# Four graph attention layers on one core: another order of the tiles, and the sum of a tile ahead of the next tile's scores

## The chip, the cores and the metric

The kernel runs on one core of one Trainium2 chip. The metric is the device time of one execution in microseconds (us). Three executions of the kernel before took 2141.3 to 2156.52 us, median 2147.66.

## What is computed

4096 nodes with 256 features go through four graph layers. Each layer normalises every node's row, applies relu, and adds to the row the result of an attention over the node's neighbours, which a 4096 x 4096 matrix of 0 and 1 names (a node has about nine, itself among them). Cut to what matters:

```
h = relu(layernorm(x));  x = x + layer0(h, adj)     # 4 heads, leaky relu 0.2, elu at the end
h = relu(layernorm(x));  x = x + layer1(h, adj)     # 1 head, result h @ W + att @ h
h = relu(layernorm(x));  x = x + layer2(h, adj)     # 4 heads, weights and biases
h = relu(layernorm(x));  x = x + layer3(h, adj)     # 4 heads, q, k, v
# layers 0 to 2: e[i,j] = leaky_relu(s_i + s_j), att = softmax over the neighbours j of i
# layer 3:       e[i,j] = q_i . k_j / 8,         att = softmax over the neighbours j of i
```

## The kernel before

The first 284 us look at the matrix: it is read once, each node's neighbours are listed, and the nodes are sorted by their number of neighbours into 32 tiles of 128 nodes. Tile t has room for `KS[t]` neighbours a node, from 23 in tile 0 (the heaviest) down to 3 in tile 31; all tiles together have 276. The change does not touch this part.

Then come the four layers, one after the other. A layer walks the 32 tiles in `ORDER`, the same in all layers; below, "position" is the place in that order, from 0, and k is a tile's `KS`. Before the change the order is three light tiles (31, 29, 27), then heavy and light ones in turn (0, 26, 1, 25, ... 11, 15), then 12, 14, 13, 28, 30. Their k are 3, 5, 5, 23, 6, 14, 6, 13, 6, 12, ... 8, 9, 8, 9, 5, 4.

For a tile, the engines do this:

- GpSimd (POOL) issues k indirect DMAs (`gp_gather`, L739). Each brings one neighbour's row of the layer's table to all 128 nodes, into a ring of 26000 floats a partition. SyncE loads the tile's own rows as row k + 1 (`sp_own`). Both wait until ring space is free: `L.after` names the number of tiles that must have been summed, at least position - 3, so at most four tiles are in flight. In layer 3, whose rows are twice as wide, it is position - 2 at some places. GpSimd also sends each finished tile of layer 3 to its place in the output (`gp_home`, L746).
- VectorE computes the scores (`vec_scores`, L1230 to L1234; in layer 3 `vec_dots`, L1245 to L1251), all in `vec_ahead`, which in layer 0 also keeps the neighbours' ranks and in layer 1 counts mutual neighbours (L1281, L1283).
- ScalarE takes the exponentials head by head (`act_exp`, L910).
- VectorE normalises them (`vec_normal`, L1258 and L1266), weighs the k + 1 rows (`vec_weigh`, L1313), sums them (`vec_sum`, L1329; the semaphore `agg` then frees ring space), adds the result to x (`vec_finish`, L1362; in layer 0 L1358 and L1360, with the elu's exponential from ScalarE, `act_below`, L918 and L920), and takes the statistics for the next layer norm (`vec_stats`, L1010 to L1015). In layer 0 it also adds the tile's projection for layer 1, three tiles late (`vec_apart`, L1369).
- ScalarE finishes the layer norm (`act_scale`, L848 to L853; `act_hidden`, relu, L866), TensorE transposes and projects the rows for the next layer (`pe_hidden`, `pe_project`), and ScalarE carries the transposed rows (`act_turned`, L875) and the result (`act_row`, L887 to L893) out and stores the latter in the next layer's table. A layer's gathers wait until all 32 tiles of its table are stored.
- In layer 3 the weighing is shared: ScalarE weighs three rows (`act_spare`, L930), VectorE the others (L1320), and the sum has two or more steps (L1338, L1341).

The engines run their own programs, written out by hand; semaphores hold them together. On VectorE a layer's loop is: weigh tile n, scores of tile n + 1, sum tile n, finish and statistics of n, normalise n + 1. In layer 0 the last two change places. On ScalarE it is: exponentials of n + 1, (layer 0: the elu's exponential of n,) layer norm and relu of n, the row of n - 1, the transposed rows of n.

Of the kernel before, what the change touches and what calls it, by code (L numbers as in the profile page):

```python
# [16 lines left out]
T = N // P  # L17
# [4 lines left out]
DEEP = 5  # L22
PAST = 1e30
KS = (23, 14, 13, 12, 12, 11, 11, 10, 10, 10, 9, 9, 9, 9, 8, 8, 8, 8, 8, 7, 7, 7, 7, 6, 6, 6, 6, 5, 5, 5, 4, 3)
ORDER = (31, 29, 27) + sum(((n, 26 - n) for n in range(12)), ()) + (12, 14, 13, 28, 30)
PAY = 2 * D + 8 + SLOTS
FLOATS = 26000
LEAD = 4
# [421 lines left out]
class Sparse:  # L450
# [178 lines left out]
    def sp_sorted(self, e):  # L629
# [5 lines left out]
            self.sp_dma(e, self.vals[:, 8 * g:8 * g + 8, :], pay[:, 8 * g:8 * g + 8, 2 * D + 8:PAY], self.vals_in[g])  # L635
        for n in range(LEAD):
            self.sp_own(e, LAYERS[0], n)
        for g in (7, 6, 0, 5, 1, 4, 2, 3):
            self.sp_dma(e, self.xs[:, 4 * g:4 * g + 4, :], pay[:, 4 * g:4 * g + 4, 0:D], self.xs_in[g])
        e.wait_ge(self.lists, 1)  # L640
        self.sp_dma(e, self.tab_d[1][0:N, :].rearrange("(t p) d -> p t d", p=P)[:, :, D + 2:D + 2 + SLOTS // 2],
# [299 lines left out]
    def act_layer(self, e, L):  # L941
        l = L.n + 1
# [6 lines left out]
        for n in range(T):  # L949
            if l == 4:  # L950
                self.act_spare(e, n)
                if n + 1 < T:
                    self.act_exp(e, L, n + 1)
                if n + 2 < T:
                    self.act_query(e, n + 2)
                continue
            if n + 1 < T:
                self.act_exp(e, L, n + 1)
            if l == 1:
                self.act_below(e, n)  # L960
            self.act_scale(e, l, n)
            self.act_hidden(e, l, n)
            if n:
                self.act_row(e, l, n - 1)
            self.act_turned(e, l, n)
# [416 lines left out]
    def vec_layer(self, e, L):  # L1382
        l = L.n + 1
# [6 lines left out]
        self.vec_ahead(e, L, 0)  # L1390
        self.vec_normal(e, L, 0)
        for n in range(T):
            self.vec_weigh(e, L, n)
            if n + 1 < T:
                self.vec_ahead(e, L, n + 1)
            self.vec_sum(e, L, n)
            if L.n:
                self.vec_finish(e, L, n)
                if l < 4:
                    self.vec_stats(e, l, n)  # L1400
            if n + 1 < T:
                self.vec_normal(e, L, n + 1)
            if L.n == 0:
                if n > 2:
                    self.vec_apart(e, n - 3)
                self.vec_finish(e, L, n)
                self.vec_stats(e, l, n)
            if L.n < 2 and n == T // 2:
                self.vec_weights(e, LAYERS[L.n + 2])
        if l == 1:  # L1410
# [239 lines left out]
```

## Time and profile before

| | |
|---|---|
| median of 3 runs | 2147.66 us (2141.3 to 2156.52) |
| the profiled execution | 2155.57 us, its span 2153.7 us |
| VectorE (DVE) busy | 1493.6 us, 69% |
| GpSimd (POOL) busy | 1117.2 us, 52% |
| ScalarE (ACT) busy | 645.4 us, 30% |
| TensorE (PE) busy | 529.0 us, 25% |
| the four layers | from 284.5 us to the end |

All rows are from the profiled execution, whose own time is 2155.57 us. A share over the whole span says little here, as five stages follow each other: a stage is read by its own window, and in it the waits of the engine that is busiest. A row in order of time has start, length, engine, line, operation, what it writes and reads with its shape, and in square brackets how long the engine was idle before it and what ended that. "issue" and "remote" there mean that the profile shows no instruction of an engine that ended the wait.

### The profile page before, as it was taken

How to read it: one execution, taken by the hardware profiler on the slowest of the kernel's cores; microseconds unless marked ns; L12 is line 12 of the kernel's file. 1: busy time of each engine (PE TensorE's matmuls, PEld its weight loads, DVE VectorE, ACT ScalarE, POOL GpSimd, SP SyncE). 2: the span in 40 equal slices, each digit the busy share in tenths (PEclk: the TensorE clock that was granted, in tenths of full speed). 3: DMA queues.
4: the chain of work that ended last, by engine and by line, in shares of the span. 5: the costliest groups of instructions: out<-in, count | busy, mean ns of one | idle time of the engine just before them, and what ended most of it. 6: DMA issues, size and time to landing. Idle time of an engine off the chain costs nothing.

```text
span 2153.7 us, 11407 instructions
## 1 busy us (share of the span) xinstructions
PE 529.0 (25%) x2092; PEld 267.8 (12%) x2092; DVE 1493.6 (69%) x2390; ACT 645.4 (30%) x2067; POOL 1117.2 (52%) x1201
## 2 busy tenths in 40 slices
PE   3555201122222212323223315254343000000000
PEld 2433100011111101111111102121111000000000
DVE  3778635678888656679776557486674596788777
ACT  5777111233233201112112213132233222233233
POOL 0000467476665276576662764575542575565762
PEclk9975555555555555555555556566667555555555
DMA  9998495344443254344432543354333675665761
GB/s 359 387 385 296 130 234 120 79 119 106 106 118 96 78 121 125 91 128 114 107 109 59 130 108 111 108 144 115 112 110 124 163 226 177 177 195 168 225 193 47
DMA packets 171383, 328.56 MB, mean 153 GB/s; under 512 B 40094, under 2 KB 83111, under 8 KB 171304
## 3 DMA queue, kind: packets, MB, share of 16 engines
q0 software_dynamic: 65920, 197.88, 34.1%
q1 hardware_dynamic: 82600, 104.48, 14.8%
q10 hardware_dynamic: 22784, 25.40, 3.4%
q14 instruction: 60, 0.49, 0.1%
q8 instruction: 19, 0.31, 0.1%
HBM read 288.94 MB, written 38.72 MB: 152 GB/s over the span
## 4 chain that ended last, share of the span: by engine, by line
DVE 42%; issue 30%; another core or an unknown queue 13%; ACT 5%; POOL 4%; DMA 2%; PE 2%; ACTq 1%; SPq 0%; DVEq 0%; POOLq 0%
DVE s_y L1329 14%; DVE s_sc L1247 4%; DVE s_ring L1245 4%; DVE s_ring L1313 3%; DVE s_y L1341 3%; POOL s_ring L739 2%; DVE ps L1338 1%; DVE s_xs L1362 1%; POOL s_pay L728 1%; ACT s_pr L910 1%; DVE s_stat L1010 1%; DMA s_adj<-in_adj_dram 1%; DVE s_sc L1232 1%; DVE ps L1266 1%
## 5 line engine op out<-in xcount | busy, mean ns | idle before, releaser
L739 POOL DMA_INDIRECT s_ring<-s_tab,s_idx x1104 | 1049.5, 951 | 753.6 <-issue 363.7
L1329 DVE TENSOR_REDUCE s_y<-s_ring 128x256 f32<-128x2304 f32 (+4 forms) x96 | 429.3, 4472 | 0.1
L1313 DVE TENSOR_TENSOR s_ring<-s_ring,ps 128x2304 f32<-128x2304 f32 (+4 forms) x96 | 260.9, 2717 | 16.1 <-DVE ps L1266 7.8
L910 ACT ACTIVATE s_pr<-s_sc,s_least 128x9 f32<-128x9 f32 (+12 forms) x416 | 124.0, 301 | 333.2 <-issue 187.0
L1258 DVE RECIPROCAL s_total<-s_total 128x4 f32<-128x4 f32 (+1 forms) x128 | 21.8, 170 | 226.2 <-ACT s_pr L910 104.3
L1509 PE MATMUL ps<-s_wx,s_hT 128*128 128x258 f32 (+1 forms) x256 | 134.8, 682 | 139.7 <-issue 82.0
L1501 PE MATMUL ps<-s_wx,s_hT 128*128 128x512 f32 x128 | 111.8, 1025 | 218.2 <-ACT s_hT L875 118.3
L728 POOL DMA_INDIRECT s_pay<-s_pay_t,s_rank_i x32 | 31.3, 979 | 241.6 <-DVE s_rank_i L1108 232.1
L930 ACT ACTIVATE s_ring<-s_ring,s_pr 128x64 f32<-128x64 f32 x384 | 98.7, 335 | 152.1 <-issue 97.3
L785 ACT ACTIVATE s_a<-s_adj 128x4096 fp8e4<-128x4096 int32 x32 | 115.4, 3606 | 16.0 <-DMA s_adj<-in_adj_dram 16.0
L848 ACT ACTIVATE s_stat<-s_stat 128x1 f32<-128x1 f32 x96 | 28.1, 293 | 293.6 <-issue 157.8
L1245 DVE TENSOR_TENSOR s_ring<-s_ring,ps 128x2304 f32<-128x2304 f32 (+12 forms) x32 | 86.9, 2715 | 30.6 <-DMA s_ring<-s_tab,s_idx 30.6
L1481 PE MATMUL ps<-s_ident,s_tb 128*128 128x128 f32 x64 | 22.0, 447 | 347.8 <-issue 170.4
L1481 PE MATMUL ps<-s_ident,s_hb 128*128 128x128 f32 x128 | 38.5, 397 | 274.9 <-issue 199.2
L1509 PEld LDWEIGHTS ps<-s_wx,s_hT 128*128 128x128 f32 x256 | 75.1, 324 | 177.8 <-issue 93.9
L1247 DVE TENSOR_REDUCE s_sc<-s_ring 128x36 f32<-128x2304 f32 (+12 forms) x32 | 87.0, 2720 | 1.1
L1230 DVE SCALAR_TENSOR_TENSOR s_sc<-s_ring 128x36 f32<-128x36 f32 (+9 forms) x96 | 17.6, 183 | 100.4 <-DMA s_ring<-s_tab,s_idx 83.1
L910 ACT ACTIVATION_READ_ACCUMULATOR s_pr<-s_sc,s_least 128x1 f32 x416 | 78.5, 189 | 21.6 <-issue 21.5
L875 ACT ACTIVATE s_hT<-ps 128x256 f32<-128x256 f32 x96 | 36.8, 383 | 150.0 <-remote 67.4
L1470 PE MATMUL ps<-s_wx,s_hT 128*128 128x264 f32 x128 | 67.4, 681 | 19.7 <-ACT s_pay_t L839 19.0
L1501 PEld LDWEIGHTS ps<-s_wx,s_hT 128*128 128x128 f32 x128 | 35.3, 304 | 258.1 <-issue 135.2
L892 ACT ACTIVATE s_tb<-ps 128x256 f32<-128x256 f32 x32 | 12.1, 379 | 181.3 <-remote 118.2
(170 smaller groups left out, 1249.8 us busy)
## 6 DMA issues: line engine op xcount, KB each, us to landing
s_adj<-in_adj_dram SPq DMA_DIRECT2D x32, 2048.0 KB, 16.6
s_ring<-s_tab,s_idx POOLq DMA_INDIRECT x1104
s_tab<-s_tb ACTq DMA_DIRECT2D x32, 256.0 KB
s_ring<-s_tab SPq DMA_DIRECT2D x32, 256.0 KB
s_ring<-s_pay SPq DMA_DIRECT2D x32, 132.0 KB
s_tab<-s_tb ACTq DMA_DIRECT2D x32, 132.0 KB
s_ring<-s_tab SPq DMA_DIRECT2D x32, 132.0 KB
s_tab<-s_pay_t ACTq DMA_DIRECT2D x16, 260.0 KB, 6.9
```

The costliest lines, as they stand in the source:

```text
L739: e.indirect_dma_start(g[:, k, 0:L.row], None, self.tab_d[L.n], bass.IndirectOffsetOnAxis(ap=self.idx[:, t, k:k + 1], axis=0)).then_inc(se ...
L785: e.activation(self.a8[:, q % 2], self.adj[:, r], ACT.Copy, saturate=False).then_inc(self.conv)
L910: m = e.activation(p[:, :, h], s[:, :, h], ACT.Exp, bias=self.least[:, j, h:h + 1], scale=-1.0, accum_out=self.total[:, j, h:h + 1])
L930: m = e.activation(v, v, ACT.Copy, scale=p[:, k, h:h + 1])
L1245: e.tensor_tensor(keys, keys, wide(self.bank(self.told_bank(n), 0, D), 1, k + 1), ALU.mult).then_inc(self.v)
L1247: e.tensor_reduce(s, keys.rearrange("p k (h d) -> p k h d", h=4), AX, ALU.add).then_inc(self.v)
L1313: e.tensor_tensor(g, g, wide(p, 3, L.hd), ALU.mult).then_inc(self.weighed)
L1329: e.tensor_reduce(y, g[:, :, 0:D].rearrange("p k d -> p d k"), AX, ALU.add).then_inc(self.agg)
L1341: e.tensor_reduce(y, over(self.product(0, b - SPARED + 1)), AX, ALU.add).then_inc(self.agg if b == k else self.v)
L1470: x = e.matmul(self.bank(7, 0, cols), self.hT[:, t % 2, k, :], self.wx[0][:, k, 0:cols], start=(k == 0), stop=(k == 1))
L1501: e.matmul(o, self.hT[:, j, k, :], wx[:, k, D:3 * D], start=(k == 0), stop=False)
L1509: x = e.matmul(o[:, 0:cols], self.hT[:, j, k, :], wx[:, k, 0:cols], start=(k == 0), stop=(k == 1 and l == 1))
```

## The change

It has four parts.

1. `ORDER` is another one. The k by position are now 5, 4, 5, 6, 5, 7, 7, 6, 7, 12, 6, 6, 7, 10, 3 (positions 0 to 14), 23 (tile 0, position 15), then 8, 13, 8, 12, 8, 9, 8, 14, 11, 11, 8, 10, 10, 9, 9, 9. Where a tile lies in the ring and what its gathers wait for follow from the order; the bound of position - 3 stays, and layer 3 has position - 2 at positions 16 to 18 and 24 to 26 (before at 5, 6 and 22).
2. In layers 0 to 2 VectorE sums tile n before it computes the scores of tile n + 1. In all layers the scores of the last tile come behind the statistics of the tile ahead of it (in layer 3, behind its finish).
3. In layer 0, what was a special place for finish and statistics goes: they come ahead of the normalising of n + 1 as in the other layers, with `vec_apart` ahead of them. On ScalarE the exponentials of n + 1 come behind the elu's exponential of n; for the last tile they come behind the relu of the tile ahead.
4. SyncE loads the x of tiles 0 to 3 (group 0) seventh in place of third.

```diff
@@ -22,7 +22,7 @@
 DEEP = 5
 PAST = 1e30
 KS = (23, 14, 13, 12, 12, 11, 11, 10, 10, 10, 9, 9, 9, 9, 8, 8, 8, 8, 8, 7, 7, 7, 7, 6, 6, 6, 6, 5, 5, 5, 4, 3)
-ORDER = (31, 29, 27) + sum(((n, 26 - n) for n in range(12)), ()) + (12, 14, 13, 28, 30)
+ORDER = (29, 30, 27, 24, 28, 20, 22, 23, 21, 4, 25, 26, 19, 9, 31, 0, 15, 2, 17, 3, 18, 12, 14, 1, 5, 6, 16, 8, 7, 10, 13, 11)
 PAY = 2 * D + 8 + SLOTS
 FLOATS = 26000
 LEAD = 4
@@ -635,7 +635,7 @@
             self.sp_dma(e, self.vals[:, 8 * g:8 * g + 8, :], pay[:, 8 * g:8 * g + 8, 2 * D + 8:PAY], self.vals_in[g])
         for n in range(LEAD):
             self.sp_own(e, LAYERS[0], n)
-        for g in (7, 6, 0, 5, 1, 4, 2, 3):
+        for g in (7, 6, 5, 1, 4, 2, 0, 3):
             self.sp_dma(e, self.xs[:, 4 * g:4 * g + 4, :], pay[:, 4 * g:4 * g + 4, 0:D], self.xs_in[g])
         e.wait_ge(self.lists, 1)
         self.sp_dma(e, self.tab_d[1][0:N, :].rearrange("(t p) d -> p t d", p=P)[:, :, D + 2:D + 2 + SLOTS // 2],
@@ -954,12 +954,14 @@
                 if n + 2 < T:
                     self.act_query(e, n + 2)
                 continue
-            if n + 1 < T:
-                self.act_exp(e, L, n + 1)
             if l == 1:
                 self.act_below(e, n)
+            if n + 2 < T:
+                self.act_exp(e, L, n + 1)
             self.act_scale(e, l, n)
             self.act_hidden(e, l, n)
+            if n + 2 == T:
+                self.act_exp(e, L, n + 1)
             if n:
                 self.act_row(e, l, n - 1)
             self.act_turned(e, l, n)
@@ -1390,21 +1392,22 @@
         self.vec_ahead(e, L, 0)
         self.vec_normal(e, L, 0)
         for n in range(T):
+            last = n + 2 >= T
             self.vec_weigh(e, L, n)
-            if n + 1 < T:
+            if L.n == 3 and not last:
                 self.vec_ahead(e, L, n + 1)
             self.vec_sum(e, L, n)
-            if L.n:
-                self.vec_finish(e, L, n)
-                if l < 4:
-                    self.vec_stats(e, l, n)
+            if L.n < 3 and not last:
+                self.vec_ahead(e, L, n + 1)
+            if L.n == 0 and n > 2:
+                self.vec_apart(e, n - 3)
+            self.vec_finish(e, L, n)
+            if l < 4:
+                self.vec_stats(e, l, n)
+            if n + 2 == T:
+                self.vec_ahead(e, L, n + 1)
             if n + 1 < T:
                 self.vec_normal(e, L, n + 1)
-            if L.n == 0:
-                if n > 2:
-                    self.vec_apart(e, n - 3)
-                self.vec_finish(e, L, n)
-                self.vec_stats(e, l, n)
             if L.n < 2 and n == T // 2:
                 self.vec_weights(e, LAYERS[L.n + 2])
         if l == 1:
```

GpSimd at the start of layer 1: the gathers (rows of 270 floats) by tile, the first of a tile that has something to wait for with its semaphores (`s_agg` is the count of summed tiles). Before:

```order

```

and now:

```order

```

Four tiles can be gathered with no sum waited for: 36 gathers before, 20 now; the 23 gathers of tile 0 were among the first.

VectorE in layer 2, around the second and third tile. Before (the lines are those of the kernel before: L1313 weighs, L1230 to L1234 are the scores, L1329 sums):

```order

```

and now (every line number is two higher, since two lines were added above: L1315 weighs, L1331 sums, L1232 to L1236 are the scores):

```order

```

The sum now follows the weighing at once, the next tile's three score operations stand between it and the addition to x (L1362 before, L1364 now).

ScalarE in layer 0, around the second tile. Before (L910 the exponentials of the next tile, L918 and L920 the elu's):

```order

```

and now:

```order

```

The elu's two operations moved ahead of the next tile's exponentials.

## Rows read from the trace of the kernel before

**Rows 1.** windows, the four layers: stretch and length in us, then busy us by engine.

```profile
284.50:732.80 448.30, 88.77 (x192) 46.84 (x192) 328.59 (x464) 126.51 (x512) 262.44 (x277) 0.50 0.46 113
732.80:1169.90 437.10, 127.67 (x258) 62.80 (x258) 307.67 (x427) 78.13 (x256) 262.67 (x276) 0.50 0.41 109
1169.90:1651.70 481.80, 187.88 (x384) 74.54 (x384) 296.05 (x352) 122.17 (x481) 262.15 (x276) 0.63 0.41 113
1651.70:2153.70 502.00, 0.00 (x0) 0.00 (x0) 380.30 (x370) 153.14 (x672) 293.97 (x308) 0.50 0.60 178
```

**Rows 2.** groups of POOL over the four layers, and one row in order of time.

```profile
L739 POOL DMA_INDIRECT s_ring<-s_tab,s_idx x1104 | 1049.5, 951 | 753.6 <-issue 363.7 <-DVE s_y L1329 167.3 <-DMA s_tab<-s_tb 76.7
...
777.47 0.95 POOL L739 DMA_INDIRECT s_ring<-s_tab,s_idx  x1 [0.30 <-issue]
```

**Rows 3.** VectorE in order of time: scores and dots that waited for gathers.

```profile
336.21 0.33 DVE L1230 SCALAR_TENSOR_TENSOR s_sc<-s_ring 128x96 f32<-128x96 f32 x1 [17.31 <-issue]
...
783.62 0.19 DVE L1230 SCALAR_TENSOR_TENSOR s_sc<-s_ring 128x24 f32<-128x24 f32 x1 [24.44 <-DMA s_ring<-s_tab,s_idx]
...
1183.11 0.18 DVE L1230 SCALAR_TENSOR_TENSOR s_sc<-s_ring 128x24 f32<-128x24 f32 x1 [3.09 <-DMA s_ring<-s_tab,s_idx]
...
1220.62 0.26 DVE L1230 SCALAR_TENSOR_TENSOR s_sc<-s_ring 128x96 f32<-128x96 f32 x1 [24.84 <-DMA s_ring<-s_tab,s_idx]
...
1703.92 6.55 DVE L1245 TENSOR_TENSOR s_ring<-s_ring,ps 128x6144 f32<-128x6144 f32 x1 [5.03 <-DMA s_ring<-s_tab,s_idx]
```

**Rows 4.** order of time, layer 2: ScalarE, VectorE and POOL in one slow stretch.

```profile
1383.62 0.38 ACT L892 ACTIVATE s_tb<-ps 128x256 f32<-128x256 f32 x1 [23.72 <-remote]
...
1391.41 0.18 DVE L1258 RECIPROCAL s_total<-s_total 128x4 f32<-128x4 f32 x1 [20.86 <-ACT s_pr L910]
...
1398.77 1.01 POOL L739 DMA_INDIRECT s_ring<-s_tab,s_idx  x1 [15.00 <-DVE s_y L1329]
```

**Rows 5.** groups of VectorE in layers 0, 1, 2 and 3, in turn; last the idle.

```profile
L1358 DVE SCALAR_TENSOR_TENSOR s_xs<-s_y,s_xs 128x256 f32<-128x256 f32 x32 | 13.7, 427 | 24.2 <-ACT s_em L920 14.6 <-issue 9.6
L1258 DVE RECIPROCAL s_total<-s_total 128x4 f32<-128x4 f32 x32 | 5.7, 178 | 52.1 <-remote 46.7 <-issue 2.6 <-ACT s_pr L910 2.2
...
L1313 DVE TENSOR_TENSOR s_ring<-s_ring,ps 128x2304 f32<-128x2304 f32 (+12 forms) x32 | 87.1, 2721 | 13.8 <-DVE ps L1266 7.8 <-issue 3.5 <-remote 1.9
L1283 DVE TENSOR_REDUCE s_hits<-s_met 128x8 f32<-128x192 bf16 (+12 forms) x32 | 11.8, 369 | 21.4 <-remote 18.3 <-DVE s_met L1281 2.1 <-issue 0.3
...
L1258 DVE RECIPROCAL s_total<-s_total 128x4 f32<-128x4 f32 x32 | 5.5, 172 | 125.9 <-ACT s_pr L910 100.2 <-issue 22.4 <-remote 3.3
...
L1338 DVE TENSOR_REDUCE ps<-s_ring 128x256 f32<-128x768 f32 x32 | 33.1, 1033 | 43.7 <-remote 31.9 <-issue 9.6 <-ACT s_ring L930 2.3
L1258 DVE RECIPROCAL s_total<-s_total 128x4 f32<-128x4 f32 x32 | 5.7, 178 | 46.1 <-issue 22.9 <-remote 22.4
```

**Rows 6.** order of time, layer 2: a quiet tile on VectorE, its softmax on ScalarE.

```profile
1560.30 0.44 DVE L1362 TENSOR_TENSOR s_xs<-s_xs,s_y 128x256 f32<-128x256 f32 x1
...
1570.08 0.43 DVE L1362 TENSOR_TENSOR s_xs<-s_xs,s_y 128x256 f32<-128x256 f32 x1
...
1571.29 0.17 DVE L1258 RECIPROCAL s_total<-s_total 128x4 f32<-128x4 f32 x1
...
1565.42 0.31 ACT L910 ACTIVATE s_pr<-s_sc,s_least 128x9 f32<-128x9 f32 x1 [0.37 <-issue]
...
1566.51 0.19 ACT L910 ACTIVATION_READ_ACCUMULATOR s_pr<-s_sc,s_least 128x1 f32 x1
```

**Rows 7.** groups of VectorE in layer 2 by shape: summing, weighing 10 rows.

```profile
L1329 DVE TENSOR_REDUCE s_y<-s_ring 128x256 f32<-128x2560 f32 x4 | 18.9, 4730 | 0.0
...
L1313 DVE TENSOR_TENSOR s_ring<-s_ring,ps 128x2560 f32<-128x2560 f32 x4 | 11.3, 2820 | 0.1
```

**Rows 8.** waits of the gather queue, and the last tile of layer 3 in time.

```profile
POOL s_ring L739 <- DVE s_y L1329: 167.3, 21, 17.2
...
2141.86 1.04 DVE L1338 TENSOR_REDUCE ps<-s_ring 128x256 f32<-128x768 f32 x1 [2.29 <-ACT s_ring L930]
```

## Prediction

> **What bounds the kernel now.** I read the layers' windows first, then each layer's waits of VectorE, then the order in time around the longest of them. The four graph layers take 448.3, 437.1, 481.8 and 502.0 us of the 2153.7 us span [rows 1]; the 284.5 us before them are not touched by the change. No engine fills a layer: VectorE is busy 328.6, 307.7, 296.1 and 380.3 us, and the gather queue has a floor of its own. One gather takes 0.95 us and the next starts 0.30 us later [rows 2], so 276 gathers a layer cost at least 276 x 1.25 = 345 us. A layer of 440 us is above both; what is lost lies in VectorE's waits, and they are of two kinds.
>
> The first is one hole at the heaviest tile. Tile 0 has 23 gathers (28.75 us) and stands fourth, behind three tiles of 3, 5 and 5. VectorE has then nothing else to do and waits 17.31, 24.44, 24.84 and 5.03 us in the four layers [rows 3]. The wait stands between weighing tile 27 and summing it, so the sum of tile 27 waits too. In layer 1 the last gather of tile 0 had been issued at 778.42 [rows 2] and VectorE went on at 783.62 [rows 3]: 5.2 us from the last issue to its use.
>
> The second kind comes back every few tiles after gathers have run without a pause for some time: signals between engines (and an engine's own) then arrive late. In layer 2 ScalarE sat 23.72 us over the row of a finished projection, and VectorE 20.86 us over the softmax that ScalarE owed it; the gather queue then paused 15.00 us because VectorE was late [rows 4], and after the pause the engines are quick again. I call this a slow stretch. The waits that hold most of them are, by layer, 52.1 (softmax), 21.4 + 25.4, 125.9 (softmax), and 46.1 + 43.7 us [rows 5]. Going through the order in time I count five, four, five and about ten of them (of the twelve waits of layer 2 one row stands here), so one costs about 10, 12, 25 and 9 us. What sets them off I can't see; that they end with a pause of the gathers I can.
>
> Between slow stretches VectorE alone sets the pace. In layer 2 a tile of 10 rows takes 1570.08 - 1560.30 = 9.78 us [rows 6]: 2.82 to weigh, 4.73 to sum [rows 7], 2.2 for the rest. That is 2.2 + 0.755 us a row, where a tile with k gathers has k + 1 rows, against 1.25 k for its gathers. A light tile (k = 6) is 7.5 us on both; a heavy one (k = 10) is 10.5 on VectorE and 12.5 in the queue.
>
> **The change part by part.**
> *Tile 0 at position 15.* Its gathers may start when position 11 is summed (four tiles in flight, as before). They need 28.75 us and 5.2 more until use: 34. VectorE meanwhile has positions 12 to 14 with k = 7, 10, 3: 8 + 11 + 4 = 23 rows x 0.755 + 3 x 2.2 = 24 us. So about 10 us of wait are left. Bounds: none, if a slow stretch of VectorE covers it; 25 as before, if the queue comes to it late. I take 10 for layers 0 to 2: 66.6 - 30 = **36.6 us won**. In layer 3 the hole was only 5.0; VectorE does 12 us a tile there (380.3/32), and I take no difference, with bounds of 15 us either way, since tile 0 and the tiles behind it fill the ring there and hold the queue two ahead in place of three.
>
> *Start of a layer.* The first tile has 5 gathers where it had 3: 2 x 1.25 = 2.5 us later in each of four layers, **10 lost**. The wait of 3.09 us before the third tile of layer 2 [rows 3] (one like it in layer 1) goes, as the second and third tiles are now 4 and 5 gathers behind a first one of 6 rows: **6 won**.
>
> *Sum ahead of scores.* No instruction is added or dropped. Cost on VectorE: the scores of the next tile (0.7 us in layer 2) now come behind the sum, and the softmax on ScalarE has less to hide under. It took from 1565.42 to 1566.70 [rows 6], 1.28 us for four heads; before, the sum of 4.73 us lay over it. Now adding to x, statistics and the negated mean lie over it: from 1570.08 to the normalising step at 1571.29 that is 1.21 us [rows 6]. So 0.1 us a tile is open in layer 2, nothing in layer 1 (one head, and two more operations behind the scores), nothing in layer 0, where adding x takes two operations and one for the projected part comes first: 3 us in sum, which I leave at 0. If that cover is gone the whole 1.3 us show in each of 30 tiles, 39 us a layer; I see no reason for it in quiet stretches, and in slow ones ScalarE comes back late from TensorE's signals in either order. What is gained: in layer 0 VectorE waited 24.2 us in sum for ScalarE's exponential before adding x [rows 5]; 1.3 us of scores and projected part now lie ahead of that. Bounds 0 and 24; most of it stands in slow stretches, which 1.3 us do not cover, so I take a quarter: **6 won**. On ScalarE in layer 0 the softmax is now queued behind that exponential (0.9 us), with the layer norm and the row's store behind it; all of these have a tile's time.
>
> *Gathers released sooner.* The sum frees ring space about 0.7 to 1.3 us sooner a tile, by the scores that stood ahead of it. The queue waited 21 times for a sum [rows 8]. Where VectorE sets the pace this only lengthens the queue's next pause: 0, with 27 us (21 x 1.3) as the other bound.
>
> *The last tile.* For tile 31 in the order the scores come behind the statistics and the softmax behind ScalarE's relu: 1.3 us open in layers 0 and 2, 0.5 in layer 1. In layer 3 the last tile's dots no longer cover ScalarE's share of the weighing: the last tile of before, which had none either, waited 2.29 us for it [rows 8]; with the softmax, some 3.5 us. **7 lost.** The last tiles are heavier (9 gathers for 4), which costs nothing as long as VectorE is behind the queue.
>
> *SyncE.* The load of x for tiles 0 to 3 goes behind two others; its first use moves from position 3 to 15. Nothing.
>
> *Slow stretches.* The holes that go were 66 us in which the gathers ran and VectorE did nothing, and the first slow stretch of each layer came later than the others (only after tiles 31, 29, 27, 0 and 26). With that time worked instead, part of it is lost again. Nothing to one more in each of layers 0 to 2 (10 + 12 + 25 = 47) are the bounds; I take a third, **16 lost**, about one of layer 1's or 0's.
>
> The Trainium skill, "Perfetto Trace Analysis", section Optimization Strategy, says that a kernel with several regimes can gain from interleaving them. The old order does that, the new one takes it apart, and the rule speaks against it; worked out from rows it is the third rival below.
>
> Sum: -36.6 + 10 - 6 - 6 + 7 + 16 = **-16 us**. Against the profiled execution's own 2155.6 us that is 2140. That execution lies 7.9 us over the median of 2147.7, within the runs' 2141.3 to 2156.5; against the median I forecast **2132 us**, 0.7% less. A measurement of this kernel can tell about 1% from no change, so most of the forecast's own range (2110 to 2150) is hardly to be told from none.
>
> **Rivals.**
> 1. *Slow stretches eat it all.* The gathers run longer without a pause, as VectorE no longer falls behind at tile 0, and each layer has one slow stretch more, at the prices above: 10 + 12 + 25 + 9 = 56 us. -32 (the sum without its last term) + 56 = +24: **2172 us**, 1.1% slower. It decides once the added stretches cost over 32 us, as those of layers 1 and 2 alone do (37). For it: they follow long runs of gathers. Against: the order puts light tiles first, where VectorE sets the pace and the queue has to pause.
> 2. *Slow stretches go away.* In the light third (positions 0 to 14, 96 gathers) the queue pauses at each tile, and one stretch less occurs in each layer: -32 - 56 = **2060 us**. Against it: the pauses are 1 to 2 us a tile, and the pause that ended a stretch was 15 [rows 4].
> 3. *Regimes taken apart.* The last 17 positions hold 180 gathers, 225 us, and VectorE's work on their 197 rows is 17 x 2.2 + 197 x 0.755 = 186 us. If VectorE catches up there it waits for gathers, up to 39 us a layer; a quarter of that, 10 a layer, eats the gain: **2148 us**, no change. Against: with its slow stretches VectorE is behind nearly everywhere.
> 4. *The earlier release counts.* The 27 us above come on top, partly: 25 more, **2107 us**.
>
> **How the numbers follow.** Forecast 0.44 (of it 0.14 faster by over 1%, 0.28 within, 0.02 slower), rival 1 0.20, rival 2 0.16, rival 3 0.10, rival 4 0.10. Faster 0.14 + 0.16 + 0.10 = 0.40; same 0.28 + 0.10 = 0.38; slower 0.22. The range reaches to rival 2 below and to rival 1 above: 2066 to 2176.
>
> **What would show it.** Right: no wait over 12 us for gathers at tile 0 in layers 0 to 2; softmax waits on VectorE of about the old sums by layer; first gather of a layer to first scores 2.5 us longer. Wrong: softmax waits in quiet stretches of a microsecond in every tile; VectorE waiting for gathers through the last third; or softmax waits in layer 2 well off 126 us, either way, which no step of the sum could then hold.

## The result, and the profile after

The changed kernel takes 2161.23 us (median of 23 runs), the kernel before 2147.39 (23 runs); the ratio is 1.0074, 95% interval 1.0053 to 1.0096. It is slower by 0.7%, where 0.7% faster was forecast. The time lies within the range given, and within the 1% that was called hard to tell from no change; more runs tell it. The profiled execution took 2178.38 us (span 2176.6), 17 us over its median, as that of before was 8 over its own, so the two profiles lie 23 us apart and the medians 14.

The layers' windows of the changed kernel (columns as in [rows 1]; setup ends at 285.9):

```profile
285.90:758.70 472.80, 88.82 (x192) 46.83 (x192) 334.39 (x465) 124.09 (x512) 261.96 (x276) 0.50 0.43 107
758.70:1196.50 437.80, 127.45 (x258) 62.87 (x258) 311.17 (x427) 78.37 (x256) 262.70 (x276) 0.50 0.41 109
1196.50:1682.60 486.10, 186.73 (x384) 74.32 (x384) 300.62 (x352) 121.55 (x481) 261.49 (x277) 0.63 0.41 112
1682.60:2176.60 494.00, 0.00 (x0) 0.00 (x0) 380.19 (x370) 152.67 (x672) 294.08 (x308) 0.50 0.60 181
```

Against [rows 1] layer 0 is 24.5 us longer, layer 1 0.7, layer 2 4.3, and layer 3 8 shorter. VectorE's busy time rose by 5.8, 3.5 and 4.6 us in layers 0 to 2, 14 us in sum, though it has the same instructions. Now VectorE's groups in layers 0 (three rows), 1 (two) and 2 (two), with the idle last; every line number is two higher than in [rows 5]:

```profile
L1360 DVE SCALAR_TENSOR_TENSOR s_xs<-s_y,s_xs 128x256 f32<-128x256 f32 x32 | 13.6, 424 | 30.9 <-ACT s_em L920 18.7 <-issue 12.2
L1232 DVE SCALAR_TENSOR_TENSOR s_sc<-s_ring 128x36 f32<-128x36 f32 (+12 forms) x32 | 6.4, 200 | 9.2 <-DMA s_ring<-s_tab,s_idx 8.1
L1260 DVE RECIPROCAL s_total<-s_total 128x4 f32<-128x4 f32 x32 | 5.5, 173 | 81.5 <-remote 78.4 <-ACT s_pr L910 1.8 <-issue 1.2
...
L1268 DVE TENSOR_TENSOR ps<-s_pr,s_total 128x9 f32<-128x9 f32 (+12 forms) x32 | 5.7, 177 | 32.7 <-remote 20.9 <-issue 10.1 <-DVE s_total L1260 1.1
L1232 DVE SCALAR_TENSOR_TENSOR s_sc<-s_ring 128x9 f32<-128x9 f32 (+12 forms) x32 | 5.5, 170 | 12.7 <-DMA s_ring<-s_tab,s_idx 11.7
...
L1232 DVE SCALAR_TENSOR_TENSOR s_sc<-s_ring 128x36 f32<-128x36 f32 (+12 forms) x32 | 6.4, 199 | 12.5 <-DMA s_ring<-s_tab,s_idx 11.5
L1260 DVE RECIPROCAL s_total<-s_total 128x4 f32<-128x4 f32 x32 | 5.7, 178 | 152.7 <-ACT s_pr L910 91.6 <-remote 42.7 <-issue 17.7
```

The scores (L1232) no longer wait for gathers at tile 0: the holes of 17.31, 24.44 and 24.84 us [rows 3] are gone, and what is left, 9.2, 12.7 and 12.5 us, is nearly all the wait before a layer's first tile. But in layer 0 the softmax wait grew from 52.1 to 81.5 us and that for the elu from 24.2 to 30.9, and in layer 2 the softmax wait grew from 125.9 to 152.7 [rows 5]. In layer 1 that of L1268 grew to 32.7 from

```profile
L1266 DVE TENSOR_TENSOR ps<-s_pr,s_total 128x9 f32<-128x9 f32 (+12 forms) x32 | 5.7, 177 | 25.4 <-remote 15.1 <-issue 8.0 <-DVE s_total L1258 1.5
```

VectorE's idle time (a window less its busy time) went from 119.7 to 138.4, from 129.4 to 126.6 and from 185.8 to 185.5 us in the three layers. What tile 0 gave back went into other waits, most of it into late signals.

One late signal of layer 0, from the order in time of ScalarE and VectorE:

```profile
596.80 0.20 ACT L910 ACTIVATION_READ_ACCUMULATOR s_pr<-s_sc,s_least 128x1 f32 x1 [0.39 <-issue]
598.20 0.29 ACT L848 ACTIVATE s_stat<-s_stat 128x1 f32<-128x1 f32 x1 [1.20 <-issue]
608.02 0.20 ACT L850 ACTIVATE s_stat<-s_stat 128x1 f32<-128x1 f32 x1 [9.53 <-remote]
...
597.79 0.15 DVE L1017 TENSOR_SCALAR s_stat<-s_stat 128x1 f32<-128x1 f32 x1
606.63 0.18 DVE L1260 RECIPROCAL s_total<-s_total 128x4 f32<-128x4 f32 x1 [8.69 <-remote]
```

ScalarE had finished the softmax at 597.00 and VectorE began to use it at 606.63, 9.6 us later; the trace has the update of the semaphore between them at 606.61. ScalarE's next step waited 9.53 us for ScalarE's own result of 598.49. Neither engine was busy. In the kernel before, two late softmaxes of layer 0, one after the other, looked like this:

```profile
392.39 0.20 ACT L910 ACTIVATION_READ_ACCUMULATOR s_pr<-s_sc,s_least 128x1 f32 x1 [1.09 <-issue]
...
379.18 0.18 DVE L1258 RECIPROCAL s_total<-s_total 128x4 f32<-128x4 f32 x1 [9.57 <-remote]
...
388.34 7.00 DVE L1329 TENSOR_REDUCE s_y<-s_ring 128x256 f32<-128x3840 f32 x1
398.81 0.18 DVE L1258 RECIPROCAL s_total<-s_total 128x4 f32<-128x4 f32 x1 [3.47 <-remote]
```

The second softmax ended at 392.59 and was used 6.2 us later, but VectorE was in the sum until 395.34 and lost 3.47 us. Of the first one's delay the sum covered nothing: it had ended before ScalarE was done, and VectorE lost 9.57 us. With the new code the sum is done before the scores are even computed, and from the scores to the normalising VectorE has about 2 us of work.

The Trainium skill, "Perfetto Trace Analysis", section The 4-stage abstract model, lists the update of the semaphore as a stage after the execution. In this trace the time goes there: the update comes 9.6 us after the end of the instruction that it tells of, and lies in no instruction's duration.

After a spell the queue stands still for longer than before. GpSimd in layer 2, after 57 gathers without a pause (tile 0's among them), a pause of 3.6 us and 8 more, where the longest such wait before was 17.2 [rows 8]:

```profile
1409.34 0.95 POOL L739 DMA_INDIRECT s_ring<-s_tab,s_idx  x1 [0.30 <-issue]
1438.31 0.94 POOL L739 DMA_INDIRECT s_ring<-s_tab,s_idx  x1 [28.02 <-DVE s_y L1331]
```

### The profile page after: what moved, and what is told of

Same layout as the page of the kernel before. It is cut to its first block, busy times and chain, and to the rows that moved or that the text cites. A ratio compares the mean times of both kernels' runs of the same rounds, so it can differ in the third digit from the quotient of the medians.

```text
span 2176.6 us, 11377 instructions
## 1 busy us (share of the span) xinstructions
PE 528.6 (24%) x2092; PEld 268.2 (12%) x2092; DVE 1507.0 (69%) x2390; ACT 642.1 (30%) x2067; POOL 1116.0 (51%) x1201
## 4 chain that ended last, share of the span: by engine, by line
DVE 42%; issue 21%; another core or an unknown queue 18%; ACT 10%; PE 4%; DMA 2%; ACTq 1%; SPq 1%; POOL 0%; DVEq 0%; POOLq 0%
DVE s_y L1331 10%; DVE s_ring L1315 8%; DVE s_sc L1249 4%; DVE s_ring L1247 4%; DVE s_y L1343 3%; ACT s_a L785 2%; PE ps L1473 2%; ACT s_pr L910 2%; DMA s_adj<-in_adj_dram 2%; DVE ps L1340 2%; DVE s_xs L1364 1%; DVE ps L1268 1%; DVE s_stat L1012 1%; DVE s_stat L1015 1%
## 5 line engine op out<-in xcount | busy, mean ns | idle before, releaser
L1331 DVE TENSOR_REDUCE s_y<-s_ring 128x256 f32<-128x2304 f32 (+7 forms) x96 | 430.3, 4482 | 3.4 <-DVE s_ring L1315 0.2
L1315 DVE TENSOR_TENSOR s_ring<-s_ring,ps 128x2304 f32<-128x2304 f32 (+7 forms) x96 | 261.1, 2720 | 20.7 <-DVE ps L1268 13.4
L910 ACT ACTIVATE s_pr<-s_sc,s_least 128x8 f32<-128x8 f32 (+12 forms) x416 | 123.8, 300 | 394.1 <-issue 212.3
L1512 PEld LDWEIGHTS ps<-s_wx,s_hT 128*128 128x128 f32 x256 | 75.1, 324 | 217.6 <-issue 140.2
L910 ACT ACTIVATION_READ_ACCUMULATOR s_pr<-s_sc,s_least 128x1 f32 x416 | 78.2, 188 | 21.5 <-issue 21.5
L1343 DVE TENSOR_REDUCE s_y<-ps 128x256 f32<-128x2560 f32 (+8 forms) x32 | 65.1, 2033 | 1.1
L1322 DVE TENSOR_TENSOR ps<-s_ring,ps 128x2304 f32<-128x2304 f32 (+9 forms) x38 | 62.7, 1650 | 1.3
L1340 DVE TENSOR_REDUCE ps<-s_ring 128x256 f32<-128x768 f32 x32 | 33.1, 1033 | 43.9 <-remote 41.9
```

The costliest lines, as they stand in the source:

```text
L910: m = e.activation(p[:, :, h], s[:, :, h], ACT.Exp, bias=self.least[:, j, h:h + 1], scale=-1.0, accum_out=self.total[:, j, h:h + 1])
L1315: e.tensor_tensor(g, g, wide(p, 3, L.hd), ALU.mult).then_inc(self.weighed)
L1331: e.tensor_reduce(y, g[:, :, 0:D].rearrange("p k d -> p d k"), AX, ALU.add).then_inc(self.agg)
L1343: e.tensor_reduce(y, over(self.product(0, b - SPARED + 1)), AX, ALU.add).then_inc(self.agg if b == k else self.v)
L1512: x = e.matmul(o[:, 0:cols], self.hT[:, j, k, :], wx[:, k, 0:cols], start=(k == 0), stop=(k == 1 and l == 1))
```

## Experiments: which half of the change costs

Theory S: signals come late once gathers have run for some 30 us, and the new order lets them run. Rival C: the new code loses, the order gains. Four kernels split the change. All ratios are to the kernel before, timed beside each on the same chip (its medians there were 2150 to 2159 us).

**Order alone.** Only `ORDER` and SyncE's loads of x as in the change.

> The new order of tiles (and of SyncE's loads of x) with the old code of VectorE and ScalarE. Theory S (signals come late once gathers have run some 25 to 30 in a row; the new order takes away the pause at tile 0 and pays it back in late signals): VectorE's waits for gathers fall to about 10 us a layer as in the changed kernel, the waits for late signals rise by 20 to 40 us in layers 0 and 2, time 2150 to 2165. Rival C (the new order pays, the code loses it: the sum ahead of the scores uncovers the softmax): time at most 2135, softmax waits of layer 2 at most 126.

Measured: 2146.39 us, ratio 0.9984 (0.9954 to 1.0015), no difference. Its profiled execution took 2131.66, 15 us under its median. The windows of layers 0 to 2, then VectorE's groups in layers 0 and 2:

```profile
283.99:732.30 448.31, 88.81 (x192) 46.88 (x192) 329.32 (x465) 126.60 (x512) 262.59 (x276) 0.50 0.44 113
732.30:1168.78 436.48, 127.25 (x258) 62.81 (x258) 307.94 (x427) 77.80 (x256) 262.29 (x276) 0.50 0.41 109
1168.78:1643.39 474.61, 190.81 (x384) 75.94 (x384) 296.10 (x352) 121.89 (x481) 262.00 (x276) 0.63 0.41 115
...
L1230 DVE SCALAR_TENSOR_TENSOR s_sc<-s_ring 128x36 f32<-128x36 f32 (+12 forms) x32 | 6.2, 194 | 9.8 <-DMA s_ring<-s_tab,s_idx 8.2 <-issue 1.6
L1258 DVE RECIPROCAL s_total<-s_total 128x4 f32<-128x4 f32 x32 | 5.7, 178 | 69.0 <-remote 41.1 <-issue 26.5 <-ACT s_pr L910 0.7
...
L1258 DVE RECIPROCAL s_total<-s_total 128x4 f32<-128x4 f32 x32 | 5.5, 172 | 146.2 <-ACT s_pr L910 107.2 <-issue 28.5 <-remote 10.5
```

The holes went, and the softmax waits rose by 17 us in layer 0 and 20 in layer 2. VectorE's idle time in the three layers fell by 9 us only, where the holes had been 66.6: the gain was taken back, but not more than that. Theory S gave 2150 to 2165, so it is not all.

**Code alone.** The old `ORDER`, the new `act_layer` and `vec_layer`.

> The old order of tiles with the new code of VectorE and ScalarE. Theory S: the waits of 17 to 25 us at tile 0 stay, late signals as before, time 2135 to 2150. Rival C: softmax waits up in all of layers 0 to 2 also in quiet tiles, time 2160 to 2175.

Measured: 2167.61, ratio 1.0088 (1.0056 to 1.0121). The code is what makes the change slower, as rival C had it: 19 us, 12 to 26 by the interval. The windows of layers 0 to 2 of its profiled execution (2158.10, 10 us under its median):

```profile
285.10:738.17 453.07, 88.84 (x192) 46.89 (x192) 333.88 (x464) 123.62 (x512) 261.77 (x276) 0.50 0.43 112
738.17:1182.84 444.67, 127.66 (x258) 62.83 (x258) 310.64 (x427) 78.92 (x256) 262.90 (x276) 0.50 0.40 107
1182.84:1651.61 468.77, 196.97 (x384) 77.65 (x384) 300.76 (x352) 122.00 (x481) 261.58 (x276) 0.62 0.42 116
```

Rival C's reason was not found: the softmax wait rose to 65.8 us in layer 0, but fell to 113.7 in layer 2. What rose is VectorE's busy time, by 5.3, 3.0 and 4.7 us, 13 in sum; with the order alone it was 1. The instructions are the same, and their lengths add up to only 2 us more, but they overlap less. What follows the weighing of ten rows in layer 2, in the kernel before and in the changed one:

```profile
1561.97 2.82 DVE L1313 TENSOR_TENSOR s_ring<-s_ring,ps 128x2560 f32<-128x2560 f32 x1
1564.71 0.19 DVE L1230 SCALAR_TENSOR_TENSOR s_sc<-s_ring 128x36 f32<-128x36 f32 x1
...
1637.67 2.82 DVE L1315 TENSOR_TENSOR s_ring<-s_ring,ps 128x2560 f32<-128x2560 f32 x1
1640.52 4.75 DVE L1331 TENSOR_REDUCE s_y<-s_ring 128x256 f32<-128x2560 f32 x1
```

The next tile's scores began 0.08 us before the weighing had ended; the sum, which reads what the weighing wrote, begins 0.03 us after. The three layers' sum of busy time is 932 to 937 us in every profile of the old code here and 944 to 947 in every profile of the new, while idle times differ more from profile to profile. So 13 of the 19 us are VectorE's longer busy time, most of it lost overlap; the other 6 are within the interval's 7 either way.

**Code of layer 0 alone, and of layers 1 and 2 alone**, both with the new order. Behind `L.n == 0`, or `L.n in (1, 2)` in the other kernel, stands the new code of `vec_layer` (and of `act_layer` in the same way), else the old:

```diff
-            if n + 1 < T:
-                self.vec_ahead(e, L, n + 1)
+            if L.n == 0:
+                ...
+            else:
+                ...
```

> New order; the new code only in layer 0 (order on VectorE and ScalarE), old code in layers 1 to 3. If layer 0's edit (ScalarE takes the elu's exponential ahead of the softmax) makes the cost: 2160 to 2170. If it is the sum ahead of the scores everywhere: 2148 to 2156. Order alone was 2146.

> New order; the new code only in layers 1 and 2, old code in layers 0 and 3. If layer 0's edit makes the cost: 2143 to 2150, as with the order alone. If it is the sum ahead of the scores everywhere: 2152 to 2162.

Measured: 2161.42, ratio 1.0042 (1.0015 to 1.0069), and 2167.97, ratio 1.0048 (1.0022 to 1.0073). Against the order alone (0.9984) either costs about 0.6%: the loss is not one edit of layer 0's. By their ratios, beside 2147 us, they are 2156 and 2158, nearer to the sum ahead of the scores everywhere than to layer 0's edit alone. In layer 2 part of it stands in quiet tiles. A tile of ten rows in layer 2, between two sums:

```profile
1635.17 0.20 DVE L1232 SCALAR_TENSOR_TENSOR s_sc<-s_ring 128x40 f32<-128x40 f32 x1
1637.21 0.18 DVE L1260 RECIPROCAL s_total<-s_total 128x4 f32<-128x4 f32 x1 [0.15 <-ACT s_pr L910]
1645.31 0.20 DVE L1232 SCALAR_TENSOR_TENSOR s_sc<-s_ring 128x40 f32<-128x40 f32 x1
```

It takes 10.14 us, where it took 9.78 [rows 6]: 0.15 is the softmax, which now shows, and the rest are overlaps of VectorE's instructions that went. That is 0.36 us a tile, 11 us in layer 2 if all tiles were quiet. In layer 0 a quiet tile of ten rows is as long as before (10.7 us), as a wait of 0.22 us for the elu went, and the loss stands elsewhere. With the new order VectorE's idle time in layer 0 is 138.4 and 135.5 us in the two kernels with the new code there, 119.0 and 126.7 in the two without; with the old order it is 119.2 against 119.7. So the new code may cost idle time in late tiles there, but only beside the new order.

## Experiments: pauses between the gathers

These ask whether the gathers' pace is what delays signals. GpSimd gets small memsets of a tile that nobody reads any more, so nothing of the result changes.

**A memset behind each gather**, of 32 or 128 numbers, in the changed kernel (`pads` is a new semaphore; a memset waits for an earlier one into the same place):

```diff
         for k in range(KS[t]):
             e.indirect_dma_start(...).then_inc(self.gat[n % 8], 16)
+            if self.padded >= 4:
+                e.wait_ge(self.pads, self.padded - 3)
+            a = 128 * (self.padded % 4)
+            e.memset(self.past[0:1, a:a + 128], 0.0).then_inc(self.pads)
+            self.padded += 1
```

> The changed kernel with one small memset on GpSimd (32 numbers, one partition) behind every gather, so that gathers follow each other some 0.1 to 0.2 us later than 1.25 us. Theory S: the late signals thin out or go; the waits of VectorE for softmax in layer 2 fall from 153 us to below 80, time 2040 to 2130 although the queue's floor rises by 276 x 0.15 = 41 us a layer. Rival R (signals are late for another reason than the pace of the gathers): the waits stay at 120 to 160 in layer 2 and the time stays or grows by up to 15 us.

> The same with a memset of 128 numbers, 0.2 to 0.3 us. Theory S: no late signals, softmax waits of layer 2 below 30, a layer at the queue's floor of 276 x 1.5 = 414 us and a head of 20, time 2040 to 2130. Rival R: waits as before, time 2170 to 2230.

Measured: 2059.63, ratio 0.9587 (0.9549 to 0.9626), and 2049.37, ratio 0.9534 (0.9491 to 0.9577). The times are as theory S had them, the reasons less so: it had softmax waits of layer 2 below 80 and below 30. The memsets fit into the 0.30 us between gathers: the median step from one gather to the next went from 1.25 us only to 1.26 and 1.31. And the softmax wait of layer 2 fell only to 129.4 and 120.4. With 128 numbers the layers are 48.7, 28.6, 32.9 and 15.4 us shorter than in the changed kernel. Part of the effect may be that GpSimd now waits for its own late signals and so slows down just then, but that part is small: ahead of its memsets GpSimd stood 24.0 and 15.0 us in the whole run.

**The same with the old code** (new order, 128 numbers):

> New order, old code of VectorE and ScalarE, and the memset of 128 numbers behind each gather as in the run before (2049 us with the new code). Theory S2 (the new code costs because the softmax comes late in spells of late signals and the sum of 4.7 us no longer lies over it): with fewer spells the cost shrinks but stays, 2032 to 2045. Rival C2 (the new code costs by itself, in every tile, about 19 us a run): 2025 to 2033. Third: the old code is no better once paced, 2046 to 2055.

Measured: 2067.16, ratio 0.9587 (0.9566 to 0.9607). With these memsets the old code is no longer the faster one: new code 0.9534, old 0.9587. That is nearest to the third case and past it: the code's sign turns.

**256 numbers behind each gather**, on three kernels: changed, before, and new order with old code.

> The changed kernel with a memset of 256 numbers behind each gather: the gathers' cadence rises to about 1.42 us, the floor of a layer to 392 us. Theory S (a spell of late signals needs gathers that outrun something): the softmax waits of layer 2, still 120 us with 128 numbers, fall below 60, time 1990 to 2050. Rival W (what helped is not the pace but that GpSimd now waits for its own late signals): waits of layer 2 stay at 100 to 130 and the time grows by the slower cadence to 2060 to 2110.

> The kernel before, with the memset of 256 numbers behind each gather. With few late signals the wait at tile 0 must show again in the time: 23 gathers x 1.41 = 32 us against three light tiles, so waits for gathers at tile 0 of 20 to 28 us in layers 0 to 2. Theory S2 (with signals on time the prediction's terms hold, order and code both pay): 2065 to 2085, against 2041 of the changed kernel with the same memset. Rival: the order is worth nothing on time either, 2035 to 2050.

> New order, old code, memset of 256 numbers behind each gather. With 128 numbers the old code was 18 us slower than the new, without any 19 us faster. Theory S2: with still fewer late signals the new code keeps its gain, so this one is 2050 to 2065. Rival: the sign was chance, 2035 to 2045.

Measured: 2041.52, ratio 0.9454 (0.9422 to 0.9485); 2064.39, 0.9554 (0.9516 to 0.9592); 2059.96, 0.9519 (0.9478 to 0.956). The step is 1.41 us. In the changed kernel the softmax wait of layer 2 fell to 94.2, not below 60: slower gathers thin the late signals out there and don't end them. GpSimd stood only 4.5 us ahead of its memsets, so rival W, its waiting for itself, is not what helps. The old code came out as theory S2 had it (the new code costs only while signals are late), the kernel before a little faster. By the ratios the code now pays, 0.65%; the order's 0.35% is within the intervals.

**A real pause.** Gathers at full rate, and behind every 20th of them eight memsets of 512 numbers, each waiting for the one before:

```diff
+            self.gathers += 1
+            if self.gathers % 20 == 0:
+                for i in range(8):
+                    if self.padded:
+                        e.wait_ge(self.pads, self.padded)
+                    e.memset(self.past[0:1, 0:512], 0.0).then_inc(self.pads)
+                    self.padded += 1
```

> The changed kernel; gathers at their full rate, but behind every 20th of them GpSimd pauses some 5 us (eight memsets, each waiting for the one before). Theory S (a run of gathers fills something that a pause of 3 to 5 us empties): runs stay under the 25 to 30 gathers after which signals came late, softmax waits of layer 2 fall from 153 us below 60, time 2000 to 2060 at a floor of 345 + 13 x 5 = 410 us a layer. Rival P (only the mean rate counts, or what is full stays full): waits of 90 to 130, time 2060 to 2120.

Measured: 2058.7, ratio 0.9532 (0.9496 to 0.9567). GpSimd in time, and VectorE's groups of layer 2:

```profile
1180.63 0.95 POOL L740 DMA_INDIRECT s_ring<-s_tab,s_idx  x1 [0.30 <-issue]
1181.57 4.51 POOL L747 MEMSET s_past<- 1x512 f32 x8
1186.25 0.95 POOL L740 DMA_INDIRECT s_ring<-s_tab,s_idx  x1 [0.17 <-issue]
...
L1240 DVE SCALAR_TENSOR_TENSOR s_sc<-s_ring 128x36 f32<-128x36 f32 (+12 forms) x32 | 6.4, 199 | 89.1 <-DMA s_ring<-s_tab,s_idx 84.0 <-issue 4.5
L1268 DVE RECIPROCAL s_total<-s_total 128x4 f32<-128x4 f32 x32 | 5.7, 178 | 25.1 <-ACT s_pr L918 12.1 <-issue 9.9 <-remote 2.0
```

The same gathers at the same 1.25 us, with 4.7 us free of them behind every 20th: the softmax wait falls from 152.7 to 25.1 us. What is left are waits for gathers, 89.1 us, since the queue's floor is now 345 + 13 x 4.4 = 402 us (a step over a pause is 5.62 us in place of 1.25). That the signals themselves are on time, and not only hidden by those waits, shows where gathers play no part: ScalarE's wait for its own result in layer 0, without the pauses and with them.

```profile
L850 ACT ACTIVATE s_stat<-s_stat 128x1 f32<-128x1 f32 x32 | 6.5, 203 | 84.5 <-remote 77.4 <-issue 5.9 <-ACT s_stat L848 0.5
L858 ACT ACTIVATE s_stat<-s_stat 128x1 f32<-128x1 f32 x32 | 6.5, 203 | 7.2 <-remote 4.4 <-ACT s_stat L856 1.9
```

So theory S holds in that the gathers delay the signals, and with pauses do so far less.

**The same pauses with the old code, and in the kernel before:**

> New order, old code, a pause of 4.7 us behind every 20th gather (the new code with it: 2059). Theory S2 (the new code costs only while the softmax comes late): with signals on time it is worth its small terms, so the old code takes 2060 to 2078. Rival: the new code costs in every tile, 2038 to 2052.

> The kernel before with the same pauses. If the prediction's terms hold once signals are on time (order 27 us, code 5), it takes 2075 to 2100. Rival: the order is worth nothing even then, 2055 to 2068.

Measured: 2069.16, ratio 0.9593 (0.9548 to 0.9638), and 2081.19, 0.9648 (0.9603 to 0.9693). With the late signals gone (the softmax wait of layer 2 is 5.9 us and 1.3 us) the order is worth 12 us and the code 10.5 more (13 by the ratios, as the two ran on different chips). Both times are in theory S2's ranges. They don't show its reason, though: the new code's lost overlap is there too (busy time 943.6 against 936.2 us), and costs nothing where the queue sets the pace.

The order is worth less than the 27 us expected of it. VectorE's scores of tile 0 in layers 0 to 2, with the new order and then with the old, both with pauses:

```profile
460.97 0.26 DVE L1238 SCALAR_TENSOR_TENSOR s_sc<-s_ring 128x96 f32<-128x96 f32 x1 [19.50 <-DMA s_ring<-s_tab,s_idx]
896.58 0.19 DVE L1238 SCALAR_TENSOR_TENSOR s_sc<-s_ring 128x24 f32<-128x24 f32 x1 [21.65 <-DMA s_ring<-s_tab,s_idx]
1330.16 0.26 DVE L1238 SCALAR_TENSOR_TENSOR s_sc<-s_ring 128x96 f32<-128x96 f32 x1 [21.29 <-DMA s_ring<-s_tab,s_idx]
...
339.63 0.26 DVE L1238 SCALAR_TENSOR_TENSOR s_sc<-s_ring 128x96 f32<-128x96 f32 x1 [22.01 <-DMA s_ring<-s_tab,s_idx]
779.23 0.19 DVE L1238 SCALAR_TENSOR_TENSOR s_sc<-s_ring 128x24 f32<-128x24 f32 x1 [28.41 <-DMA s_ring<-s_tab,s_idx]
1216.86 0.26 DVE L1238 SCALAR_TENSOR_TENSOR s_sc<-s_ring 128x96 f32<-128x96 f32 x1 [29.31 <-DMA s_ring<-s_tab,s_idx]
```

At its new place tile 0 still makes VectorE wait some 20 us a layer once signals are on time (a pause among its 23 gathers is part of that). That it didn't in the changed kernel is because VectorE came to it late.

**Shorter pauses** of the same mean rate: five memsets behind every 20th gather (3.0 us), three behind every 12th (1.8 us).

> The changed kernel, pause of 3.0 us behind every 20th gather: floor 345 + 13 x 3.0 = 384 us a layer. In the first traces a pause of 3.2 us put off the next spell and one of 2.0 did not, so the softmax waits of layer 2 should stay below 70: 2020 to 2055. If 4.7 us is needed: waits over 100, 2070 to 2110.

> The changed kernel, pause of 1.8 us behind every 12th gather, the same mean rate as the run with 3.0 us behind every 20th. If the mean rate counts (a store that fills and empties evenly): the same time within 10 us. If a pause must have a length: late signals as with the full rate, 2090 to 2130.

Measured: 2096.77, ratio 0.9741 (0.969 to 0.9792), and 2113.15, 0.9782 (0.9725 to 0.984). The softmax waits of layer 2 are 108.0 and 127.7 us. 3.0 us is too short, against what the first traces seemed to say. The two times differ by 16 us, but their intervals overlap, so whether a pause's length counts beside the mean rate stays open. The mean rate may explain the longer pause too (rival P): with pauses spread over the gathers the step is 1.38 us in both of these and 1.47 with pauses of 4.7 us, and with memsets of 32, 128 and 256 numbers 1.26, 1.31 and 1.41. The wait of layer 2 is least by far at 1.47.

**Three tiles in flight in place of four** (`LEAD = 3`):

> The changed kernel with at most three tiles in flight in place of four: the queue has to pause a tile earlier when VectorE falls behind. Theory S: a spell of late signals ends some 10 us sooner, but in quiet stretches a tile more often waits for its gathers; 2110 to 2150, softmax waits of layer 2 at 90 to 125. Rival: spells are not ended by the pause; waits as before and gathers later, 2170 to 2200.

Measured: 2115.09, ratio 0.9763 (0.9716 to 0.981), softmax wait of layer 2 130.8 us, a little above the 90 to 125 expected. A queue that is let run less far is faster, by 3% against the changed kernel.

**A pace by layer:** 256 numbers in layers 0 and 3, 128 in layer 1, the pause of 4.7 us in layer 2; and the same with 128 numbers and a longer row of memsets behind every 24th gather in layer 2.

> The changed kernel with a pace by layer: 256 numbers behind each gather in layers 0 and 3, 128 in layer 1, in layer 2 no memset but a pause of 4.7 us behind every 20th gather. Theory S: each layer is as long as in the run that it is taken from: 285 + 417 + 409 + 434 + 477 = 2022. If layers influence each other (what is full stays full over a layer's end): 2035 to 2055.

> The same, but in layer 2 both: 128 numbers behind each gather and behind every 24th 20 of these memsets in a row, some 5 us. Floor of layer 2 276 x 1.31 + 11 x 5 = 417 us; softmax waits under 25, layer 2 at 428 to 440, time 2016 to 2030.

Measured: 2026.58, ratio 0.939 (0.9361 to 0.9419), and 2036.17, 0.944 (0.9409 to 0.9472). The windows of the first:

```profile
284.47:704.94 420.47, 88.81 (x192) 46.87 (x192) 332.45 (x465) 124.32 (x512) 347.20 (x552) 0.50 0.48 120
704.94:1116.72 411.78, 127.21 (x258) 62.80 (x258) 311.13 (x427) 77.82 (x256) 316.88 (x552) 0.50 0.44 116
1116.72:1550.47 433.75, 199.11 (x384) 78.09 (x384) 300.59 (x352) 120.78 (x481) 319.74 (x388) 0.63 0.46 125
1550.47:2027.56 477.09, 0.00 (x0) 0.00 (x0) 380.55 (x370) 149.43 (x672) 378.17 (x584) 0.50 0.63 187
```

Each layer is within 3 us of the run that its pace comes from, which fits that a layer's late signals come from its own gathers. This version is 6.1% faster than the kernel before. The second missed its 2016 to 2030: in layer 2 the softmax wait is 39.2 us, not under 25, and the layer takes 441.6, though the mean step there (1.51 us) is longer than with the pauses alone. That speaks for the free stretch beside the mean rate, by one profile each.

## Why the prediction was wrong

Order and code were forecast at -17 us (its slow stretches included) and +1. By their own runs they are -3 (-10 to +3) and +19 (12 to 26). What the prediction named as a mark of its being wrong came: softmax waits of layer 2 well off 126 us, at 152.7.

*Sum ahead of scores, "3 us in sum, which I leave at 0": the step that gave the sign.* The code's terms came to 1 us lost (the elu's wait 6 won, the last tile 7 lost). The step saw that no instruction is added or dropped, and priced the softmax alone. What the runs show in its place is 13 us more busy time on VectorE, mostly overlaps of neighbouring instructions that the new order of steps ends. In quiet tiles of layer 2 0.1 us a tile was reckoned and 0.36 measured, of which the softmax is 0.15.

The step also said that in slow stretches ScalarE comes back late from TensorE's signals in either order. That fits layer 2, where the code alone did not raise the softmax wait. In layer 0 the softmax's own signal is late; there the sum had lain over part of the delay (2.75 of 6.2 us for the second of the two softmaxes shown, nothing for the first), and now about 1 us of work does. With the new order layer 0 has 9 to 19 us more idle time under the new code, which this lost cover may explain; with the old order it has none more. What the cover was worth is not shown, and 6 of the code's 19 us stay open.

*Slow stretches, "I take a third, 16 lost": this term was too small.* With the order alone the holes closed and VectorE's idle time in layers 0 to 2 fell by 9 us: some 50 us came back as other waits, three times what was taken and a little over the upper bound of 47. Rival 1 had the mechanism. What was held against it, that light tiles ahead make the queue pause, does not hold: the pauses there are short, and pauses of 3.0 us did not stop the late signals.

*Tile 0: "about 10 us of wait are left".* In the changed kernel nothing is left, but this is mostly not the order's doing: it is the term's own lower bound, a slow stretch that covers the wait. With the signals on time 20 us a layer are left, and the order pays 12 us, not the 33 that its terms with the layers' start gave (36.6 - 10 + 6).

*The elu's wait in layer 0* was to fall by 6 us. With the code alone it fell by 8, to 16.3 us; in the changed kernel it rose by 6.7, as more of it stands in late tiles there.

*Gathers released sooner* was put at 0 since VectorE sets the pace. With pauses the queue does, and there the new code is worth 10.5 us, which rival 4's mechanism would explain, in a state that this kernel is not in. That it is the earlier release was not tried by itself.

*What came out as said:* the start of a layer (the wait before the first scores of layer 2 is 11.5 us, 2.3 more than before) and layer 3 within its 15 us. The last tile cost less than its 7: its softmax shows 1.8 and 1.9 us in layers 0 and 2, and its two waits in layer 3, 0.94 and 1.35, are 2.29 together, as much as its wait for ScalarE's rows before [rows 8]. Rival 3, regimes taken apart, had "no change" for the order, and the order alone changed nothing; but its waits for gathers in the last third are not there, the scores wait 9.8 and 12.5 us in layers 0 and 2, most of it before the first tile. The stated range is said to reach to rival 2 below, but rival 2's 2060 lies outside its 2066.

## What to carry to other kernels

Where a wait's releaser had long finished, the price is in the signal. A queue of gathers that runs without a pause can cost other engines more than it wins: try a pause in it, before reordering anything. When a hole in a busy engine is closed, ask what the hole had let recover, and whether it is closed or only covered by another wait. And moving an instruction has a price even where none is added: steps that overlapped by 0.1 us stop doing so when one reads what the one ahead of it writes, most of 13 us in 96 tiles here.

## What the runs showed of the hardware

Gathers at 1.25 us delay the signals of other engines, by 6.2 and 9.6 us in the rows above, while the queue itself keeps its pace; 4.7 us of pause behind every 20th gather ends most of it (152.7 to 25.1 us of softmax wait in layer 2). The first late softmax of layers 0, 2 and 3 of the changed kernel, in VectorE's order of time:

```profile
322.41 0.18 DVE L1260 RECIPROCAL s_total<-s_total 128x4 f32<-128x4 f32 x1 [7.93 <-remote]
...
1225.94 0.18 DVE L1260 RECIPROCAL s_total<-s_total 128x4 f32<-128x4 f32 x1 [5.29 <-remote]
...
1714.93 0.18 DVE L1260 RECIPROCAL s_total<-s_total 128x4 f32<-128x4 f32 x1 [7.04 <-remote]
```

These waits begin 29, 24 and 25 us after the first gather of their layer, though a row of layer 3 (512 floats) is nearly twice as wide as one of layer 2 (264): this speaks against the bytes as what brings them on. A memset of 0.19 us behind a gather of 0.95 raises the step only from 1.25 to 1.31 us.

What the signals queue behind is not settled. The Trainium skill, "NOTIFIC — the notification-queue block", section Overflow: three behaviours, one of which stalls the engine, says that the block that writes trace records holds its producers back when its own pipeline is full. No run here shows whether that is at work. What the trace shows is that its records thin out as the signals grow late: it holds 98 semaphore updates from 285 to 290 us, and 6 to 8 in each 5 us from 305 to 325. All executions here were recorded, one without recording was not tried, so it stays open whether signals are late, and pauses pay, without it.
